# A new order of the work up to layer 1's first part

**Profile.** How to read it: one execution, slowest core, us unless ns; L and a number is a source line. 1 busy time by engine, 2 the same in 40 slices (tenths; PEclk the granted TensorE clock), 3 DMA queues, 4 the chain that set the end, 5 groups by cost and what they waited for, 6 DMA issues and landing times.

```text
span 202.5 us, 2717 instructions
## 1 busy us (share of the span) xinstructions
PE 196.6 (97%) x866; PEld 157.2 (78%) x866; DVE 159.3 (79%) x317; ACT 99.7 (49%) x157; POOL 84.8 (42%) x77
## 2 busy tenths in 40 slices
PE   7999999999999999999999999999999999999992
PEld 2448888888788888888888888888888888888871
DVE  0499999969899958966998998999977684960822
ACT  3899999998954635124161424236262611142100
POOL 4244589689757778883524331010000000257200
PEclk9999999999999999999999999999999999999999
DMA  6999939366994728099996676899499518810106
GB/s 196 395 419 409 422 153 261 86 152 207 165 223 76 215 39 118 2 179 230 356 306 230 117 155 206 279 415 271 107 248 383 212 13 292 226 39 3 52 0 215
DMA packets 19810, 40.88 MB, mean 202 GB/s; under 512 B 3280, under 2 KB 7376, under 8 KB 18768
## 3 DMA queue, kind: packets, MB, share of 16 engines
q1 hardware_dynamic: 16688, 36.20, 53.7%
q0 software_dynamic: 2816, 4.20, 13.8%
q10 hardware_dynamic: 288, 0.26, 0.4%
HBM read 30.16 MB, written 8.40 MB: 190 GB/s over the span
## 4 chain that ended last, share of the span: by engine, by line
PE 92%; DVE 2%; DMA 2%; ACT 1%; issue 0%; SPq 0%
PE bank L1799 32%; PE bank L1735 22%; PE bank L1813 16%; PE bank L1760 11%; PE bank L1786 5%; PE bank L1719 3%; DMA wide_raw<-in_W_t 2%; PE bank L1749 2%; PE bank L1775 1%; DVE hexp L1278 1%; ACT wide L973 1%; DVE wide L1259 0%; DVE hexp L1271 0%; DVE x_sb L1399 0%; DVE hexp L1285 0%; DVE acts L1293 0%
## 5 line engine op out<-in xcount | busy, mean ns | idle before, releaser
L1799 PE MATMUL bank<-acts,ring 128*128 128x512 f32 x288 | 66.7, 389 | 0.0
L1799 PEld LDWEIGHTS bank<-acts,ring 128*128 128x128 f32 x288 | 54.0, 188 | 11.2
L1735 PE MATMUL bank<-wide,acts 128*128 128x512 f32 x192 | 45.8, 392 | 0.2 <-DVE acts L1293 0.2
L1735 PEld LDWEIGHTS bank<-wide,acts 128*128 128x128 f32 x192 | 35.6, 188 | 9.1 <-issue 1.0
L1813 PE MATMUL bank<-ring,wide 128*128 128x512 f32 x144 | 33.7, 390 | 0.0
L1813 PEld LDWEIGHTS bank<-ring,wide 128*128 128x128 f32 x144 | 27.0, 188 | 5.6
L879 POOL DMA_INDIRECT x_sb<-y_table,ff_row x16 | 25.8, 1611 | 11.8 <-DMA ff_row<-f_table,f_row 4.2
L978 ACT CAST ring<-ring_raw 128x1024 fp32r<-128x1024 f32 x24 | 24.9, 1052 | 8.1 <-DMA ring_raw<-in_down_t 4.9
L1265 DVE TENSOR_TENSOR ring<-ring_raw,ring 128x1024 fp32r<-128x1024 f32 x20 | 24.3, 1226 | 4.8 <-ACT ring L978 4.8
L893 POOL TENSOR_TENSOR wide<-hexp,wide 128x512 fp32r<-128x512 f32 x4 | 5.2, 1290 | 45.5 <-ACT wide L1077 45.5
L1760 PE MATMUL bank<-ring,first_xnT 128*128 128x512 f32 x96 | 23.4, 394 | 0.0
(11 more groups left out here) (94 smaller groups left out, 247.2 us busy)
## 6 DMA issues: line engine op xcount, KB each, us to landing
ring_raw<-in_gate_up_t SPq DMA_DIRECT2D x16, 512.0 KB, 7.5
x_sb<-in_x SPq DMA_DIRECT2D x4, 1024.0 KB, 12.8
ring_raw<-in_down_t SPq DMA_DIRECT2D x8, 512.0 KB, 7.7
y_table<-val SPq DMA_DIRECT2D x16, 256.0 KB, 3.4
out<-x_sb SPq DMA_DIRECT2D x16, 256.0 KB, 4.5
val<-in_x SPq DMA_DIRECT2D x4, 1024.0 KB
acts_raw<-blocks SPq DMA_DIRECT2D x32, 64.0 KB, 2.5
ctxT<-in_ctx_t SPq DMA_DIRECT2D x4, 256.0 KB, 6.1
```

The lines of the kernel that those rows point to most:

```text
L1735: last = nc.tensor.matmul(bank[Y_BANK[n]][:, :], hT[:, b % 2, c, w, t * P:(t + 1) * P], W1p[:, c, v, :], start=False, stop=(c == KC - 1 an ...
L1799: last = nc.tensor.matmul(bank[(UP_BANK if half else GATE_BANK)[KC * e + c]][:, :], ring[:, r % RING, w, col:col + P], xnT[:, (e - 1) % 2, ...
```

**Old kernel.**

| what | before |
|---|---|
| median time of 3 runs | 207.12 us |
| lowest and highest | 206.37, 208.1 us |
| the profiled execution | 204.34 us, span 202.5 us |
| TensorE matmul busy | 196.6 us (97%) |
| VectorE busy | 159.3 us (79%) |
| ScalarE busy | 99.7 us (49%) |
| GpSimd busy | 84.8 us (42%) |
| chain that ended last | TensorE 92%, VectorE 2%, DMA 2%, ScalarE 1% |

**Reference program.**

```python
def gat_layer(x, adj, W, a_self, a_neigh, b):
    feat = jnp.einsum('nf,hfo->hno', x, W)
    ...
    e = jax.nn.leaky_relu(e, LRELU_ALPHA)
    e = e + MASK_VAL * (1.0 - adj)[None, :, :]
    alpha = jax.nn.softmax(e, axis=-1)
    out = jnp.einsum('hnm,hmo->hno', alpha, feat) + b[:, None, :]
    out = jnp.transpose(out, (1, 0, 2)).reshape(out.shape[1], -1)
    return jax.nn.elu(out)
...
x = x + gat_layer(gat_layer(ctx_512, adj, W0, ..., b0), adj, W1, ..., b1)   # adj = _layernorm(x), per batch
...
xn = _layernorm(x)
x4 = xn.reshape(B, G, E, H)
gu = jnp.einsum('bgeh,ehd->bged', x4, gate_up_proj)
gate, up = (gu[..., :I], gu[..., I:])
inter = jax.nn.silu(gate) * up
x = x + jnp.einsum('bgei,eih->bgeh', inter, down_proj).reshape(B, N, H)
```

**Modification.**

- TensorE's warm-up is 28 matmuls of 128 columns in place of 8 of 512, and its constant is written by VectorE instead of GpSimd; the constant in hexp is gone.
- The load of W0 is split: its first 128 columns come first under a semaphore of their own.
- ScalarE takes the first exponential before it rounds W1's first half, and rounds the first part of h and seeds the first bank earlier. VectorE follows the same order. TensorE's first part of layer 1 stands before the last part of layer 0 of batch 1.
- VectorE takes two low parts of h of batch 3 (parts 0 and 1) before a search and before a step on rows; GpSimd's inverse and VectorE's normalisation for expert 0, batch 1, each stand one step earlier.

```diff
-WARM = 8
+WARM = 28
...
+        w0_first = sem("w0_first")
+        warm_made = sem("warm_made")
...
         def _(pool):
-            nc.gpsimd.memset(ones_bf[:, :], 1.0).then_inc(consts_made, 1)
-            nc.gpsimd.memset(hexp[:, 0, :], 1.0).then_inc(consts_made, 1)
             nc.gpsimd.memset(ones[:, :], 1.0).then_inc(consts_made, 1)
...
-            pool.wait_ge(consts_made, 7)
+            pool.wait_ge(consts_made, 5)
...
             def w0_parts():
+                pool.wait_ge(w0_first, 16)
                 l0_parts(0, w_loaded[0], W0_f[:, :], W0p)
...
+            x2_inverse(0, 1)
             follow(2, 0)
-            x2_inverse(0, 1)
             follow(2, 1)
...
-            act.dma_start(W0_f[:, :], W0_t).then_inc(w_loaded[0], 16)
+            act.dma_start(W0_f[:, 0:P], W0_t[:, 0:P]).then_inc(w0_first, 16)
+            act.dma_start(W0_f[:, P:D], W0_t[:, P:D]).then_inc(w_loaded[0], 16)
...
-            act.wait_ge(consts_made, 5)
+            act.wait_ge(consts_made, 3)
...
+            h_exp_of(0, 0)
             w_high(1)
-            h_exp_of(0, 0)
             h_exp_of(0, 1)
             h_exp_of(0, 2)
+            h_high(0, 0)
             h_below(0, 1)
+            seed(0)
             h_exp_of(0, 3)
-            h_high(0, 0)
-            seed(0)
...
+            nc.vector.memset(ones_bf[:, :], 1.0).then_inc(warm_made, 1)
             mark = dve.mark_branch_hint_location()
             h_below(0, 0)
+            h_value(0, 0)
             w_low(1)
-            h_value(0, 0)
             h_below(0, 2)
+            h_low(0, 0)
             h_value(0, 1)
             h_value(0, 2)
-            h_low(0, 0)
...
+            h_low(3, 0)
             find_top(3, 0)
-            h_low(3, 0)
+            h_low(3, 1)
             rows(2)
             y_value(10)
-            h_low(3, 1)
...
+            normalize(0, 1)
             h_value(3, 3)
-            normalize(0, 1)
...
                 if n == 0:
+                    pe.wait_ge(w0_first, 16)
+                if n == 1:
                     pe.wait_ge(w_loaded[0], 16)
...
-            pe.wait_ge(consts_made, 3)
-            warm = hexp[:, 0, :].bitcast(BF16)
+            pe.wait_ge(warm_made, 1)
             for k in range(WARM):
-                nc.tensor.matmul(bank[k % 8][:, :], ones_bf[:, :], warm[:, 0:512], start=True, stop=True)\
+                nc.tensor.matmul(bank[7 - k // 4][:, k % 4 * P:(k % 4 + 1) * P], ones_bf[:, :], ones_bf[:, :], start=(k % 4 == 0), stop=True,
+                                 skip_group_check=True)\
                     .then_inc(warm_done, 1)
-            pe.wait_ge(consts_made, 8)
+            pe.wait_ge(consts_made, 6)
...
             layer0(1, 2)
-            pe.wait_ge(h_made, 2)
-            layer0(1, 3)
             pe.wait_ge(w_lo, 1)
             wait_h_lo(pe, 0)
             layer1_part(0, 0)
+            pe.wait_ge(h_made, 2)
+            layer0(1, 3)
             layer1_part(1, 0)
```

More of the change, by code:

```diff
@@ L1403, in ctx_maximum @@
                 dve.wait_ge(again_loaded, 16)
-                dve.wait_ge(consts_made, 8)
+                dve.wait_ge(consts_made, 6)
                 nc.vector.tensor_reduce(rowmax[:, 0:1], val[:, :, :], AX.XY, ALU.max, apply_absolute_value=True)\
```

**After the run.** New time over old: 0.9956, so close to no change.

| what | before | after |
|---|---|---|
| median, 21 runs each, taken in turn | 206.1 us (204.68 to 208.1) | 205.11 us (203.89 to 207.08) |
| ratio after to before, with its 95% interval | | 0.9956 (0.9938 to 0.9975) |
| the profiled execution | 204.34 us, span 202.5 us | 204.36 us, span 202.6 us |

The change makes the kernel 0.44% faster, about 0.9 us (0.5 to 1.3 us by the interval). The two profiled executions do not show that: they are as long as each other. The profiled execution of before happens to be shorter than each of before's 21 timed runs (204.34 against 204.68 us), so what the change is worth has to come from many runs, and the traces can only say where single executions differ.

A forecast was written before the change was run, and what follows sets the result against it. TensorE was taken to bound the kernel, gapless from 13.92 us nearly to the end. Fitting the first exponential into ScalarE's wait for W1 gave minus 0.6 us, the whole sum: 206.5 us, range 205.0 to 207.6.

The forecast's parts named there:

- 206.5 us, 0.6 us less, and most likely within 1%: Whole kernel: minus 0.6 us, little of it lost later; chance 0.78 of within 1%, 0.12 of faster by more.
- From 14 us on TensorE works without a gap, so the change pays by letting that stretch begin earlier: TensorE from 13.92 us, layer 1 onward: gapless nearly to the end, so only an earlier beginning pays; a gap would cost.
- The first exponential moves into time in which ScalarE waited for W1, so that ScalarE's first stretch ends 0.6 us earlier: ScalarE before W1 lands at 6.01 us: the 0.58 us exponential fits there, so work up to 12.88 ends about 0.6 earlier.
- VectorE's low part of h takes 0.95 us, a fixed term: VectorE's low part of h's second part: 0.95 us from 12.92, between ScalarE's rounding and TensorE's start at 13.92.
- The earlier start of layer 1's first part earns little by itself: TensorE, layer 1's first part: starting well before 12.27 us alone earns nothing more, since TensorE meets the same second part.
- The moves in the later batches only keep producers ahead: Moves in batches 0, 1 and 3: they only keep later producers ahead, with no term in the sum.
- Slower, if a small warm-up matmul costs half of a large one: TensorE's warm-up: 28 matmuls take 5.6 us, layer 0 begins some 2 us late, kernel about 208.7 us; slower-by-over-1% chance 0.10.

**Why the prediction was right, and where its reason was not.**

The main cause is the new start, everything up to layer 1's first part. With the start alone, the later steps left where they were, the kernel took 204.76 us against 205.67 for the kernel before, ratio 0.9951 (0.9926 to 0.9976), as good as the whole change timed beside it (205.12 us). An earlier set of runs had given the start alone 204.87 us against 205.29, ratio 0.9982 (0.9959 to 1.0004), which by itself decides nothing. With the later moves alone, in the kernel before, the ratio was 1.0004 (0.9977 to 1.0031). What in the new start pays is shown only in part.

- *206.5 us, 0.6 us less, and most likely within 1%.* Right in direction and near in size: 205.11 us, ratio 0.9956, about 0.9 us less with an interval of 0.5 to 1.3 us. The 206.5 itself is 1.4 us too high, 1.0 of it because the kernel before took 206.1 us in 21 runs and not the 207.12 of the first three. That the 0.6 us lies inside the interval is luck: the step that was to give it did not happen (next point).
- *From 14 us on TensorE works without a gap, so the change pays by letting that stretch begin earlier.* That TensorE bounds the kernel was right. Gapless it is not: TensorE counts as busy for all 50.00 us from 50 to 100 us, and its weight loads still wait in there (timeline of before):

```profile
51.27 1.23 PEld L1735 LDWEIGHTS bank<-wide,acts 128*128 128x128 f32 x6 [0.28 <-DVE acts L1297]
```

- *The first exponential moves into time in which ScalarE waited for W1, so that ScalarE's first stretch ends 0.6 us earlier.* This step failed. ScalarE began its stretch at 6.03 us before; in five traces with the new start (two of them with the later moves undone) the first exponential began at 6.07 to 6.57 us. Splitting W0's load put the bias b0 third in ScalarE's queue of loads: it landed at 5.9 to 6.4 us, against 4.5 to 5.0 in traces with W0 in one load, and the exponential needs it. Layer 0, which began at half pace in these five traces, would have held the exponential until 5.7 to 6.4 us anyway (an estimate from its weight loads), so b0 was not the only obstacle. The rounding of h's second part, which was to end 0.6 us before 12.88, ended at 12.84 to 13.34. With b0's load moved forward the exponential did run at 5.20 us, but then W0's second part held layer 0 up for 1.09 us, and TensorE's second part of layer 1 began at 13.75 us, inside the 13.64 to 14.12 of the changed start. ScalarE's wait in the trace of before, which was to be filled, and b0's landing there (timeline):

```profile
4.50 0.21 ACT L1084 ACTIVATE b_neg<-b_col 128x4 f32<-128x4 f32 x1 [1.35 <-DMA b_col<-in_b_t]
...
6.03 1.06 ACT L973 ACTIVATE wide<-wide_raw 128x1024 fp32r<-128x1024 f32 x1 [1.33 <-DMA wide_raw<-in_W_t]
```

- *VectorE's low part of h takes 0.95 us, a fixed term.* It was not fixed. It is 0.69 to 0.77 us in all five traces with the new start; 0.95, and once 0.81, were the length of a step that ran against GpSimd's split of batch 3's context. In the five traces in which a low part of h began well into GpSimd's subtraction, 0.15 us or more before its end, the low part ended 0.55 to 0.56 us after it (13.87 after 13.32 in the kernel before), so what the step costs is set by when GpSimd ends. The subtraction in the trace of before, which takes 1.27 to 1.29 us where neither low part runs against it (timeline):

```profile
11.46 1.86 POOL L843 TENSOR_TENSOR ring<-ctxT,ring 128x512 fp32r<-128x512 f32 x1
```

  In a trace with the old order and the new warm-up the first low part took 1.56 us that way and TensorE's first part of layer 1 waited until 13.67 us. The new order makes that first low part at 9.4 to 9.9 us, before that context lands at about 11 us; the second was still stretched by the end of the subtraction in two of the five traces (0.71 and 0.77 us). Holding GpSimd back in the kernel before took 0.26 us out of the stretch from ScalarE's rounding of W1 to TensorE's second part (7.63 us against 7.89).
- *The earlier start of layer 1's first part earns little by itself.* Right: in the trace after it began at 11.84 us instead of 12.27, and the second part at 14.12 instead of 13.92.
- *The moves in the later batches only keep producers ahead.* Right in the sum. They do remove a wait: TensorE's weight loads waited 0.15 to 0.71 us for batch 3's first low part in the six traces without them and not at all in the five with them. Where both were timed side by side, the trace of the whole change led that of the start alone by 0.39 us at 57 us and had lost it again by 163 us, to waits of 0.42 and 0.26 us before the fourth expert's first products, which also stand in traces without the moves. Another trace of the whole change waited 0.36 and 0.49 us for the first expert's transposed input.
- *Slower, if a small warm-up matmul costs half of a large one.* It did not: 28 took 3.17 us, 0.113 us each, against about 0.40 for one of the eight large ones, and layer 0 began at 4.07 to 4.29 us with the new start, against 4.55 before.

What stays open: the traces with the new start reach TensorE's second part at 13.71 us in the median, 0.2 us ahead of the 13.92 of before (13.83 with the later moves alone), and the timed gain is 0.5 to 1.3 us. Part of the rest may be scatter. In the two sets of runs that timed it, none of 24 runs of the start alone was above 205.5 us, and 27 of the 64 runs of the kernel before were, while their fastest are close (204.29 against 204.66 us). A collision that costs 0.1 to 0.9 us, depending on how the two steps fall, would scatter in that way. But the whole change, which has the same start, scatters too (203.89 to 207.32 us, 12 of its 45 runs above 205.5). That the collision is what lengthens the kernel before was only argued: no long execution of that kernel itself was traced. Holding GpSimd back made it slower (ratio 1.0033), with the collision now on the low part of W1's second half (1.72 us against 1.20), and the new order alone, whose trace has no collision there, gained nothing that its interval can tell from zero. Nor is it settled how the gain is shared between the order of the steps (alone 0.9982, 0.9956 to 1.0009) and the warm-up with the split load (alone 0.9978, 0.9957 to 0.9999).

**What to carry to other kernels.**

Before counting on a step to fill an idle stretch, list everything that the step waits for after the change, small operands included: here a 2 KB bias, pushed one place back in a queue by splitting a load, held the step up, and with the bias moved forward the second part of the split load held up the next ones. Where the steps of two engines stretch each other, as VectorE's and GpSimd's did here (0.68 us became 0.81 to 1.56), a step's length in one trace is not its price: compare it with the same step elsewhere in the profile, and place it where the other engine's step does not run. A stretch in which an engine counts as busy throughout can still hold waits; look for them in its weight loads. And when an effect is smaller than the scatter of single executions, time the parts and the whole side by side, since the median of the kernel before alone was 205.29 us in one set of runs and 205.89 us in another.

**What was not expected of the hardware.**

Layer 0's first matmuls ran at half pace in the trace after although a warm-up of 3.17 us had just ended. TensorE's weight loads there (timeline; the idle time before each is taken here as the wait for the matmul ahead):

```profile
5.28 0.34 PEld L1732 LDWEIGHTS bank<-ctxT,W_f 128*128 128x128 f32 x1 [0.52 <-issue]
6.13 0.21 PEld L1732 LDWEIGHTS bank<-ctxT,W_f 128*128 128x128 f32 x1 [0.52 <-issue]
6.58 0.19 PEld L1732 LDWEIGHTS bank<-ctxT,W_f 128*128 128x128 f32 x1 [0.24 <-issue]
7.01 0.19 PEld L1732 LDWEIGHTS bank<-ctxT,W_f 128*128 128x128 f32 x1 [0.24 <-issue]
```

They are 0.85 us apart up to 6.13 and 0.43 to 0.45 us from there on, which is the ratio of the two levels of TensorE's clock, 1.2 and 2.4 GHz; the granted clock of the windows from 0 to 5 and 5 to 10 us reads 1.00 all the same, so no row shows what set the pace. In the profiled execution of before the loads were 0.43 us apart from 4.98 us on. At what time the pace doubles differed from one execution to the next: about 5.7 us with the new warm-up and split load in the old order of steps, about 7 us with the old warm-up and the new order, where the first exponential had to wait for layer 0 until 7.01 us.
